# Reading the second copy of the high inverse-transformed rows for two steps at once

### What does this kernel compute?

```python
def _spectral_conv(x, w):                       # x: B, 32, 64, 64
    x_ft = jnp.fft.rfft2(x, norm='ortho')
    out = jnp.einsum('bixy,ioxy->boxy', x_ft[:, :, :20, :20], w.astype(x_ft.dtype))
    out_ft = jnp.zeros((B, w.shape[1], H, W // 2 + 1), dtype=x_ft.dtype)
    out_ft = out_ft.at[:, :, :20, :20].set(out)
    return jnp.fft.irfft2(out_ft, s=(H, W), norm='ortho')

for sw, cw, cb in ((sw0, cw0, cb0), (sw1, cw1, cb1), (sw2, cw2, cb2), (sw3, cw3, cb3)):
    x1 = _spectral_conv(x, sw)
    x2 = jnp.einsum('bchw,oc->bohw', x, cw) + cb[None, :, None, None]
    x = _gelu(x1 + x2)
```

### Which lines change?

The scratch is laid out as (step, `r`, `ky` and high/low, row) and `v_out` likewise. A step's buffer is written with two DMAs, one per `r`, of 64 partitions and 256 KB each. The 16 rows of a step are read as before. The second copy of the high rows is read with 8 rows for step 0, then with 16 rows at once for steps 1 and 2, and 16 for steps 3 and 4; the last of these is issued at the very end of the pass. `i2_mat` gets its rows in the new order. TensorE waits on one semaphore, for all eight reads of a pass, where it waited on two. The bytes moved are the same; a pass has 18 of these DMAs instead of 15.

```diff
+def again_row(k, j):
+    return 80 + j if k == 0 else 88 + (k - 1) // 2 + 2 * (8 * ((k - 1) % 2) + j)
...
-    i2 = i2.reshape(2, KYB, KYS, S).transpose(1, 0, 2, 3).reshape(2 * M2, S)
+    i2 = i2.reshape(2, KYB, KYS, S).transpose(2, 0, 1, 3).reshape(KYS, 2 * KYB, S)
+    i2_high, i2_low = split16(i2)
+    i2_rows = np.zeros((3 * 2 * M2, S), np.float32)
+    for k in range(KYS):
+        for j in range(2 * KYB):
+            i2_rows[[(2 * j) * KYS + k, (2 * j + 1) * KYS + k]] = i2_high[k, j]
+            i2_rows[again_row(k, j)] = i2_low[k, j]
...
-        v_out = sb("v_out", [128, 2, 2, KYB, HB * C], F16)
+        v_out = sb("v_out", [128, 2, KYB, 2, HB * C], F16)
...
-        v_dram = scratch.rearrange("k a b y h n -> k (a b y h n)").rearrange("k (s y r h n) -> k s y r h n", s=2, y=KYB, r=2, h=S)
+        v_dram = scratch.rearrange("k a b y h n -> k (a b y h n)").rearrange("k (r q h n) -> k r q h n", r=2, q=2 * KYB, h=S)
+        v_dram_rows = v_dram.rearrange("k r q h n -> (k r q) (h n)")
...
-        v_moved = [sem("v_moved0"), sem("v_moved1")]
+        v_moved = sem("v_moved")
...
-        MOVES = 16 * 2
+        MOVES = 16 * (KYS + 3)
...
-            eng.wait_ge(v_out_written[k % 2], p * ((3, 2)[k % 2] * 16) + (k // 2 + 1) * 16)
-
-        def wait_moved(eng, p, k):
-
-            eng.wait_ge(v_moved[k % 2], p * ((3, 2)[k % 2] * MOVES) + (k // 2 + 1) * MOVES)
+            eng.wait_ge(v_out_written[k % 2], p * ((3, 2)[k % 2] * 32) + (k // 2 + 1) * 32)
+
+        def wait_moved(eng, p):
+
+            eng.wait_ge(v_moved, p * MOVES + MOVES)
...
-                            sp.dma_start(v_dram[k, :, :, :, :, :].rearrange("s y r h n -> (r h) (s y) n"),
-                                         v_out[:, k % 2, :, :, :].rearrange("p s y n -> p (s y) n")).then_inc(v_out_written[k % 2], 16)
+                            for r in range(2):
+                                sp.dma_start(v_dram[k, r, :, :, :].rearrange("q h n -> h q n"),
+                                             v_out[r * S:(r + 1) * S, k % 2, :, :, :].rearrange("p y s n -> p (y s) n")).then_inc(v_out_written[k % 2], 16)
                         k = step - READ_LAG
                         if k >= 0:
                             wait_written(sp, p, k)
-                            sp.dma_start(v_rows[k:80:KYS, :, :].rearrange("p h n -> p (h n)"),
-                                         v_dram[k, :, :, :, :, :].rearrange("s y r h n -> (s y r) (h n)")).then_inc(v_moved[k % 2], 16)
-                            sp.dma_start(v_rows[80 + k:120:KYS, :, :].rearrange("p h n -> p (h n)"),
-                                         v_dram[k, 0, :, :, :, :].rearrange("y r h n -> (y r) (h n)")).then_inc(v_moved[k % 2], 16)
+                            sp.dma_start(v_rows[k:80:KYS, :, :].rearrange("p h n -> p (h n)"), v_dram_rows[16 * k:16 * k + 16, :]).then_inc(v_moved, 16)
+                            if k == 0:
+                                sp.dma_start(v_rows[80:88, :, :].rearrange("p h n -> p (h n)"), v_dram_rows[0:16:2, :]).then_inc(v_moved, 16)
+                            elif k % 2 == 0:
+                                at = 88 + (k - 2) // 2
+                                sp.dma_start(v_rows[at:at + 31:2, :, :].rearrange("p h n -> p (h n)"), v_dram_rows[16 * (k - 1):16 * (k + 1):2, :])\
+                                    .then_inc(v_moved, 16)
...
-                        wait_moved(pe, p, KYS - 1)
-                        wait_moved(pe, p, KYS - 2)
+                        wait_moved(pe, p)
```

More of the change, by code:

```diff
@@ L93, in transforms @@
         "f1_mat": f1_mat.reshape(128, 2 * TJ).astype(np.float32), "f2_mat": both(f2).astype(np.float32),
-        "i1_mat": stack(i1).astype(np.float32), "i2_mat": stack(i2).astype(np.float32),
+        "i1_mat": stack(i1).astype(np.float32), "i2_mat": i2_rows,
         "identity": np.eye(128, dtype=np.float32), "places": places.astype(np.float32),
@@ L258, in v_part @@
         def v_part(k, hl, n):
-            return v_out[:, k % 2, hl, :, 128 * n:128 * (n + 1)].rearrange("p k (o b) -> p k o b", b=QB)
+            return v_out[:, k % 2, :, hl, 128 * n:128 * (n + 1)].rearrange("p k (o b) -> p k o b", b=QB)
         def act_chunk(hl, n):
```

### Where does the old version spend its time?

The page is one execution under the profiler, slowest core; times in us unless marked ns, Lnnn a source line. Parts: engine busy times, 40 slices in busy tenths (PEclk is TensorE's granted clock), DMA queues, the critical chain, the costliest instruction groups (busy, mean ns, idle before and its releaser), DMA issues. The chain is left out here.

```text
span 3437.7 us, 99677 instructions
## 1 busy us (share of the span) xinstructions
PE 2639.5 (77%) x40740; PEld 1904.3 (55%) x40740; DVE 2067.7 (60%) x3491; ACT 1820.0 (53%) x2909; POOL 279.4 (8%) x278
## 2 busy tenths in 40 slices
PE   4897988889798888878888887888546656756666
PEld 1675775467676536767753676765334434433443
DVE  4565666656565665656665565656556566566555
ACT  3465666546565654656665465656414344444435
POOL 1000000000000000000000000000003223222325
PEclk9999988789898877989897898988768667767767
DMA  6345472235547223454722355372100000000000
GB/s 179 87 104 154 93 173 80 24 87 107 152 92 173 79 23 89 102 157 91 173 80 28 83 110 151 90 165 87 34 4 1 8 9 1 7 9 8 1 4 8
DMA packets 614640, 267.01 MB, mean 78 GB/s; under 512 B 441582, under 2 KB 608742, under 8 KB 609126
## 3 DMA queue, kind: packets, MB, share of 16 engines
q1 hardware_dynamic: 614182, 260.42, 31.8%
HBM read 166.57 MB, written 93.80 MB: 76 GB/s over the span
## 5 line engine op out<-in xcount | busy, mean ns | idle before, releaser
L573 DVE TENSOR_TENSOR act_hl<-act,act_hl 128x1024 f16<-128x1024 f32 x320 | 392.1, 1225 | 81.8 <-ACT act L418 75.2
L697 PE MATMUL psum<-f_hl,pixT 128*128 128x40 f16 x8192 | 275.8, 187 | 160.5 <-DVE rows L590 73.1
L669 PE MATMUL psum<-act_hl,conv_hl 128*128 128x512 f16 x1536 | 380.9, 384 | 0.7 <-issue 0.7
L697 PEld LDWEIGHTS psum<-f_hl,pixT 128*128 128x128 f16 x8192 | 252.3, 101 | 193.0 <-issue 98.9
L678 PE MATMUL psum<-ident,act_hl 128*128 128x128 f16 x4096 | 317.4, 232 | 19.6 <-DVE pixT L577 19.6
L590 DVE TENSOR_TENSOR rows<-psum,rows 128x320 f16<-128x320 f32 x512 | 231.2, 485 | 160.6 <-ACT rows L426 158.6
L426 ACT ACTIVATE rows<-psum 128x320 f16<-128x320 f32 x512 | 207.9, 449 | 212.1 <-PE psum L697 207.3
L418 ACT ACTIVATE act<-psum,bias 128x1024 f32<-128x1024 f32 x256 | 274.3, 1111 | 63.9 <-PE psum L734 63.8
L1283 POOL TENSOR_TENSOR eg_hl<-eg,eg_hl 128x384 f16<-128x384 f32 x256 | 239.7, 937 | 658.6 <-ACT eg_hl L1323 656.2
L623 DVE TENSOR_TENSOR v_out<-psum,v_out 128x512 f16<-128x512 f32 x320 | 206.1, 686 | 135.5 <-ACT v_out L466 135.4
L678 PEld LDWEIGHTS psum<-ident,act_hl 128*128 128x128 f16 x4096 | 260.7, 105 | 35.3 <-DVE pixT L577 26.2
(11 more groups left out here) (202 smaller groups left out, 4822.5 us busy)
## 6 DMA issues: line engine op xcount, KB each, us to landing
scratch_dram<-v_out SPq DMA_DIRECT2D x160, 512.0 KB, 4.0
v_rows<-scratch_dram SPq DMA_DIRECT2D x160, 512.0 KB
v_rows<-scratch_dram SPq DMA_DIRECT2D x160, 256.0 KB
mixw<-split_weights_dram SPq DMA_DIRECT2D x64, 240.0 KB, 5.9
mixw<-split_weights_dram SPq DMA_DIRECT2D x64, 160.0 KB, 5.6
act_hl<-in_sw_dram SPq DMA_DIRECT2D x4, 1600.0 KB, 9.2
split_weights_dram<-pixT SPq DMA_DIRECT2D x2, 1600.0 KB, 11.3
split_weights_dram<-mixw SPq DMA_DIRECT2D x2, 1600.0 KB, 5.8
```

The costliest lines, as they stand in the source:

```text
L573: nc.vector.tensor_tensor(act_chunk(1, at), act_whole(n), act_chunk(0, at), ALU.subtract).then_inc(act_low, 1)
L669: last = nc.tensor.matmul(out, weights[a], data[b], start=start and n == 0, stop=stop and n == 2)
L697: last = nc.tensor.matmul(rows_bank(t)[:, TJ * j:TJ * (j + 1)], whole, f1_hl[:, s, :], start=s == 0, stop=s == 1)
```

### How fast was the old version?

| what | value |
| --- | --- |
| median of three runs | 3448.32 us (3436.27 to 3449.7) |
| profiled execution, its time / its span | 3439.49 us / 3437.7 us |
| mean granted TensorE clock | 0.826 |
| busy: PE / DVE / ACT / POOL | 2639.5 / 2067.7 / 1820.0 / 279.4 us |
| `scratch_dram<-v_out` | 160 DMAs of 512.0 KB, 4.0 us to landing |
| `v_rows<-scratch_dram` | 160 of 512.0 KB and 160 of 256.0 KB |
| DMA packets | 614640; under 8 KB 609126 |
| HBM read / written | 166.57 MB / 93.80 MB |

### What was predicted before the run?

The spectral part was taken as bound by TensorE and its handing back and forth with ScalarE and VectorE. Gaps -14, direct wait -5, ScalarE's waits +3: in all -16, from 3448 to 3432 us, range 3402 to 3456.

### What happened to the run time?

New time over old: 1.0322, so slower.

The changed kernel took 3553.22 us (median of four runs, 3540.93 to 3558.68) against 3442.3 us for the kernel before in the same comparison: ratio 1.0322, 95% interval 1.0292 to 1.0352. It is slower by about 111 us.

A forecast was written before the change was run, and what follows sets the result against it.

The forecast's parts named there:

- A row was taken to go to one engine: Reads on the sixteen DMA engines: 32 KB row 1.5 us on one; pairing cuts 7.5 to 4.5 us, backlog up to 3 us shorter.
- TensorE's stalls at the head of a pass: Spectral part, 14 gaps without a releaser, 52.8 us: each to shrink by about 1 us, -14 us.
- such gaps are waits for instructions: Gaps at the head of a pass: instructions come late because their transfer stands behind the data; 14 gaps, 52.8 us.
- TensorE's direct wait for the rows: Second inverse waits for the rearranged reads 8 times, 10.7 us: half to go, -5 us.
- The second write: 160 more issues off TensorE's path may lengthen ScalarE's 30.5 us of waits for written buffers by a tenth, +3 us.
- The strongest way to the slower side: Even load delays instructions, gaps a quarter longer (+13); halved writes land later (+8 at ScalarE): 3469 us; slower had chance 0.13.

### Why was the prediction wrong?

The prediction was 3432 us, a small gain, with 3402 to 3456 us as its range; the kernel came out at 3553 us, 3.2% slower. The main cause of the loss is that the change put the SBUF side of its DMAs (the side of the on-chip memory with its 128 partitions) on partitions where they run slower, in two places:

- The write of a step was cut at partition 64. With that alone, in the old layout and with the old reads, the kernel took 3495.8 us against 3430.8 (+1.7%). The same cut made between even and odd partitions cost 0.6%, and a cut between high and low parts over all 128 partitions nothing that shows (0.9995, interval 0.9943 to 1.0046). While only writes ran, the GB/s divided by the busy share of the DMA engines were 238 with the halves, 286 with even and odd, 296 with the single write.
- The second copy of the high rows lands on partitions that lie closer together, called crowded below; those of the kernel before are called spread. The single stride that a 16-row read needs was bought with 80 to 87 for the first step and every other partition behind that, where each step had 80, 85 ... 115. With the crowded partitions alone, each step's 8 rows read by themselves (unpaired) and nothing else changed, the kernel before took 3523.5 us against 3434.2 (+2.65%). In the changed kernel with its reads unpaired, the spread partitions gave back 64 us (3566.5 to 3502.2). In the changed kernel the first 8-row read of a pass, to partitions 80 to 87, took a mean of 3.67 us a row, against 1.87 us before.

With the split write in place the partitions cost 64 us and without it 89 us, so the two overlap and do not simply add. Both of them with the reads unpaired cost 136 us over the kernel before; the changed kernel, which also pairs the reads, lost 111 us.

The Trainium skill, "SBUF — State Buffer", in "Door 1: The DMA port swizzle", says that DMAs reach SBUF through 16 ports, that partitions 0 to 63 lie on only 8 of them and 64 to 127 on the other 8, and that four neighbouring partitions share one. Under "Can I just issue two DMAs to hit both halves?" it says that two such DMAs serialize. By that map an 8-row copy landed on six or seven ports before. In the changed kernel the one to 80 to 87 lands on two, and a paired copy of 16 rows on eight, two rows to each; the other 8-row copies of the unpaired kernels land on four. The runs agree in direction: the halves were slower though one followed the other in the queue, and the copy on two ports took twice as long a row. The size is milder here: that page of the Trainium skill has 196 against 328 GB/s at 1 MiB for 64 and 128 partitions, and these writes of 512-byte pieces went at 238 against 296. That it is this map, and not some other drawback of neighbouring partitions, no run here shows. An effect of where the halves lie in DRAM is made unlikely by two kernels with the write by halves, one in the old layout (+1.7%) and one in the new (+1.9%).

The points of the prediction, one by one:

- A row was taken to go to one engine, so that a read of 8 rows fills half the engines and a paired one balances them, up to 3 us a pass. This is the step that failed. It took the time of a DMA as bytes per engine at one rate, 22 GB/s, whatever partitions the engines wrote to or read from. That a row is one packet holds, and with a mean of 1.69 us before, the estimate of 1.5 us for it was near. But the time is not fixed: on partitions 80 to 87 a row took 3.67 us, over all reads the mean rose to 2.27 us, and the engines' time on the same bytes from 1093 to 1285 us. Of these 192 us the reads carry 138 and the 512-byte pieces of the writes 44. The pairing did not shorten the reads' time on the engines, it lengthened it: in the changed kernel with 8 rows at a time, on the same partitions, the mean was 1.98 us.
- TensorE's stalls at the head of a pass were to shrink, -14 us. They stayed, 52.8 to 50.4 us, and 25 us of like stalls came up elsewhere. With the crowded partitions alone the head stalls grew to 62.4 us, and in the first pass the granted clock was 0.50 to 0.57 from 154 to 160 us, where the kernel before was back at 1.00 by 156 us. That such gaps are waits for instructions is borne out by the traces: in the kernel before and the changed one, all 37 gaps of TensorE of over 2 us without a releaser between 150 us and the end of the spectral part (14 and 23) ended 1.2 to 2.0 us after a 16 KB packet of instructions had landed, where about one moment in ten lies so behind such a landing. The packets themselves took 0.9 to 1.8 us, so what was late was their start; whether it was the data that held them up was not tested.
- Half of TensorE's direct wait for the rows was to go, -5 us. It went from 10.7 to 14.1 us. Unpairing the reads raised it to 66.0 us, and the spread partitions brought it back to 12.8. So the pairing shortens that wait on the crowded partitions, and the spread ones do as much without it. What it gains in time stays open: the ratio to the kernel before was 1.0381 (1.0337 to 1.0425) without it, 1.0322 (1.0292 to 1.0352) with it.
- The second write was to lengthen ScalarE's waits for written buffers by a tenth, +3 us. Right place, wrong size: 30.5 us became 66.4, and 68.6 with the split by halves alone. The number of DMAs is the smaller part of it: the cut by high and low, with as many, had 41.8 us of such waits and no loss of time.
- The strongest way to the slower side was named as 3469 us, from even load meeting the instruction transfers and writes that land later. The second half of it is in the result; the two together were still 84 us short.
- The new order of rows in DRAM, which the prediction did not price, cost nothing that shows: with the write by halves and the second copy on spread partitions the ratio was 1.0174 in the old layout and 1.0194 in the new one.

How 192 us of DMA time becomes 111 us of run time: the longer DMAs act through `v_out`'s two buffers (TensorE waits for VectorE 77.9 us instead of 45.8), through more stalls of TensorE without a releaser (28.8 instead of 4.0 us at L685), and through the clock, which makes the same matmuls 44 us longer.

What is open: why the even and odd cut costs 0.6%, when its packets took no longer than those of the single write (29.0 against 29.1 ns for 512 bytes); what the pairing is worth by itself; and how much of the loss the first 8-row read and the paired reads carry each, as no run had the paired reads on spread partitions or moved the first read alone.

### What carries over to other kernels?

Two DMAs with the same bytes, pieces and number of partitions can differ in speed by a fifth or more through which partitions they touch: compare GB/s divided by DMA share before and after, and be wary of any change that cuts a transfer at partition 64 or moves its rows from spread to neighbouring or alternate partitions. When a descriptor is to be simplified by reordering rows, first ask what the new order does to the SBUF side, and keep the spread. A split that keeps all 128 partitions in both parts had no cost that shows here (0.9995, interval 0.9943 to 1.0046).

### What did the runs show of the hardware that was not expected?

- A second DMA per step of 256 KB over all 128 partitions, 160 more in the run, cost nothing that shows (0.9995, interval 0.9943 to 1.0046), and its median time from issue to landing was 3.3 us against 4.0 for the single one.
- 160 reads of 256 KB, a third of the bytes read back, slowed a 3434 us kernel by 89 us when their rows landed on partitions 80 to 87 and on every other one of 88 to 119, in place of every fifth. In the first pass the 16-row read of step 2 then held the issuing queue for 3.22 us; the like one before took 1.01 us.
- TensorE's long gaps without a releaser end with instructions: 37 of 37 of over 2 us in the spectral part of the two kernels' traces ended 1.2 to 2.0 us after a 16 KB instruction packet had landed.
